# First attention: output turned back one group later, copies and shifts in another order, rings of 5 and 7

## The edit

`back(G)` and `copy_out(G)` move from iteration G+1 of their loops to iteration G+2: `back(G-2)` now stands right behind `turn(4G)` on TensorE, `copy_out(G-2)` right behind `exp(4G)` on ScalarE. `scale_out(G-2)` stays in iteration G on VectorE but moves ahead of the third shift, together with the copy of head 4G-1. ScalarE copies head 4G+2 at the end of its own iteration, behind `exp(4G+3)`, where it did so at the start of the next. The ring of exponentials goes from 6 to 5 heads, that of transposed heads from 6 to 7. The late jobs' copies on VectorE come ahead of its copy of head 4G+1. `back` gets a wait for the scaling of the group before.

```diff
-RING0 = 6
+RING0 = 5
+RING_T0 = 7
...
-        probT = sb("probT", [P, RING0, S], F32)
+        probT = sb("probT", [P, RING_T0, S], F32)
...
                 def copy_turned(n):          # ScalarE, and the same on VectorE
-                    if n >= RING0:
-                        act.wait_ge(s["weighed"], (n - RING0) // 4 + 1)
-                    act.activation(probT[:, n % RING0], turn_ps[n % 2][:], ACT.Copy).then_inc(s["ev_act"], 1)
+                    if n >= RING_T0:
+                        act.wait_ge(s["weighed"], (n - RING_T0) // 4 + 1)
+                    act.activation(probT[:, n % RING_T0], turn_ps[n % 2][:], ACT.Copy).then_inc(s["ev_act"], 1)
...
                 for G in range(GROUPS0 + DRAIN0):        # ScalarE
-                    if G:
-                        copy_turned(4 * G - 2)
                     exp(4 * G)
+                    copy_out(G - 2)
                     exp(4 * G + 1)
                     copy_turned(4 * G)
                     exp(4 * G + 2)
                     for job in late_jobs(G - 1):
                         evict(job)
                     exp(4 * G + 3)
+                    copy_turned(4 * G + 2)
                     for job in early_jobs(G):
                         evict(job)
-                    copy_out(G - 1)
...
                 def back(G):                             # TensorE
                     if 0 <= G < GROUPS0:
                         pe.wait_ge(s["oT_out"], G + 1)
+                        if G:
+                            pe.wait_ge(s["o_part"], G)
                         pe.transpose(o_ps[:, P:2 * P], oT[:, G % 2], c["ident"][:]).then_inc(s["backed"], 1)
...
                     turn(4 * G)
+                    back(G - 2)
                     turn(4 * G + 1)
                     scores(G + 1)
                     turn(4 * G + 2)
...
                     turn(4 * G + 3)
-                    back(G - 1)
                     for job in late_jobs(G):
                         do(job)
...
                 for G in range(GROUPS0 + DRAIN0):        # VectorE
-                    for i in range(4):
-                        shift(4 * G + i)
+                    shift(4 * G)
+                    shift(4 * G + 1)
+                    copy_turned(4 * G - 1)
+                    scale_out(G - 2)
+                    shift(4 * G + 2)
+                    shift(4 * G + 3)
...
-                    scale_out(G - 2)
-                    copy_turned(4 * G - 1)
+                    for job in late_jobs(G - 1):
+                        evict(job)
                     early_piece(G)
                     copy_turned(4 * G + 1)
-                    for job in late_jobs(G - 1):
-                        evict(job)
```

More of the change, by code:

```diff
@@ L733, in weigh @@
                             mm = pe.matmul(o_ps[32 * i:32 * i + 32, 0:P], v[:, b % 2, a, h * D0:h * D0 + D0],
-                                           probT[:, (4 * G + i) % RING0, a * P:a * P + P], start=(a == 0), stop=(a == 3))
+                                           probT[:, (4 * G + i) % RING_T0, a * P:a * P + P], start=(a == 0), stop=(a == 3))
                     mm.then_inc(s["weighed"], 1)
@@ L828, in copy_turned @@
                     dve.wait_ge(s["turned"], n + 1)
-                    if n >= RING0:
-                        dve.wait_ge(s["weighed"], (n - RING0) // 4 + 1)
-                    dve.tensor_copy(probT[:, n % RING0], turn_ps[n % 2][:]).then_inc(s["ev_dve"], 1)
+                    if n >= RING_T0:
+                        dve.wait_ge(s["weighed"], (n - RING_T0) // 4 + 1)
+                    dve.tensor_copy(probT[:, n % RING_T0], turn_ps[n % 2][:]).then_inc(s["ev_dve"], 1)
                 def scale_out(G):
```

## The computation

```python
q = _w8a8_linear(x, wq, bq)                  # quantised; heads of 32
k = cond @ wk.T + bk
v = cond @ wv.T + bv
scores = einsum('bhnd,bhld->bhnl', q, k) * inv_sqrt_d + mask[:, None]
attn = softmax(scores, axis=-1)
o = einsum('bhnl,bhld->bhnd', attn, v)
return _w8a8_linear(o, wo, bo)
```

## Where the time went without the edit

| what | value |
|---|---|
| time, median of 3 runs | 2698.28 us (2697.51 to 2705.16) |
| profiled execution: its time / its span | 2693.96 us / 2692.2 us |
| exponentials of the first attention (L574) | 256, from 46.1 to 486.4 us of the span |
| busy share of the whole span | PE 92%, DVE 64%, ACT 51%, POOL 39% |

### Profiler output for the unedited kernel

One profiled execution on the slowest core, in us unless ns is written; L12 is line 12 of the kernel. 1 busy time (PEld: TensorE's weight loads), 2 busy tenths in 40 slices (PEclk: granted clock), 3 DMA queues, 4 the chain that ended last, 5 costly groups with the idle time before them and its releaser, 6 DMA issues. The chain is left out here.

```text
span 2692.2 us, 45612 instructions
## 1 busy us (share of the span) xinstructions
PE 2473.0 (92%) x15628; PEld 1963.9 (73%) x15628; DVE 1722.4 (64%) x3753; ACT 1385.2 (51%) x3511; POOL 1040.8 (39%) x993
## 2 busy tenths in 40 slices
PE   7899998599997999998899999999999997399994
PEld 4666664377775788887899999899999996255552
DVE  6767688688776666665676666666666665522221
ACT  4777767466664444444655555555555554022221
POOL 3344321356654555655322222222222221155552
PEclk8999999799998999999999999999999998699997
DMA  4101021200103555556711522331141227799997
GB/s 141 48 23 46 26 79 60 82 7 32 55 32 114 192 185 196 179 186 230 215 46 60 173 74 60 120 101 48 56 149 48 56 72 235 226 304 298 300 300 150
DMA packets 221287, 337.01 MB, mean 125 GB/s; under 512 B 23939, under 2 KB 105219, under 8 KB 220547
## 3 DMA queue, kind: packets, MB, share of 16 engines
q1 hardware_dynamic: 203747, 290.70, 33.9%
q0 software_dynamic: 14912, 39.85, 6.5%
q10 hardware_dynamic: 2400, 3.55, 0.4%
HBM read 227.70 MB, written 110.53 MB: 126 GB/s over the span
## 5 line engine op out<-in xcount | busy, mean ns | idle before, releaser
L2176 POOL TENSOR_SCALAR a_prob<-a_prob,a_rinv 128x640 f32<-128x640 f32 (+3 forms) x256 | 253.8, 992 | 700.3 <-DVE a_rinv L2330 700.3
L2320 DVE CUSTOM_DVE_ANT_0 a_prob<-a_s_ps,a_future,a_rs 128x640 f32<-128x640 f32 (+3 forms) x256 | 277.3, 1083 | 224.9 <-PE a_s_ps L139 217.2
L2200 ACT ACTIVATE a_probT<-a_t_ps 128x512 fp32r<-128x512 f32 (+3 forms) x512 | 237.4, 516 | 333.5 <-PE a_t_ps L2250 333.5
L2336 DVE TENSOR_TENSOR a_probT<-a_t_ps,a_probT 128x512 fp32r<-128x512 f32 (+3 forms) x512 | 277.0, 583 | 67.0 <-ACT a_probT L2200 64.3
L2191 ACT ACTIVATE a_prob<-a_prob,a_nb 128x640 f32<-128x640 f32 (+3 forms) x256 | 252.9, 988 | 9.2 <-DVE a_nb L2320 9.2
L137 PE MATMUL a_o_ps<-a_probT,a_v 128*128 128x256 f32 x832 | 245.5, 295 | 0.0
L139 PE MATMUL a_o_ps<-a_probT,a_v 128*128 128x256 f32 x832 | 233.0, 280 | 0.0
L138 PE MATMUL a_o_ps<-a_probT,a_v 128*128 128x256 f32 x832 | 232.3, 279 | 0.0
L2250 PE MATMUL a_t_ps<-kept_ident,a_prob 128*128 128x128 f32 x1664 | 225.0, 274 | 2.0 <-POOL a_prob L2176 2.0
L2250 PEld LDWEIGHTS a_t_ps<-kept_ident,a_prob 128*128 128x128 f32 x1664 | 194.0, 141 | 24.4 <-POOL a_prob L2176 2.1
L716 PEld LDWEIGHTS a_bank<-kept_ident,a_prob 128*128 128x128 f32 x1024 | 113.3, 144 | 122.0 <-ACT a_prob L574 91.8
(11 more groups left out here) (308 smaller groups left out, 6578.9 us busy)
## 6 DMA issues: line engine op xcount, KB each, us to landing
expert_ring<-in_w_gate SPq DMA_DIRECT2D x64, 384.0 KB, 18.8
expert_ring<-in_w_up SPq DMA_DIRECT2D x64, 384.0 KB, 19.6
expert_ring<-in_w_down SPq DMA_DIRECT2D x64, 384.0 KB, 23.0
l_q_hi<-p_turned SPq DMA_DIRECT2D x64, 256.0 KB, 2.4
l_q_lo<-p_turned SPq DMA_DIRECT2D x64, 256.0 KB, 2.1
h_split<-l_q_hi SPq DMA_DIRECT2D x62, 256.0 KB, 3.1
h_split<-l_q_lo SPq DMA_DIRECT2D x62, 256.0 KB, 3.8
l_v_hi<-p_vs SPq DMA_DIRECT2D x32, 256.0 KB, 2.3
```

The costliest lines, as they stand in the source:

```text
L2176: pool.tensor_scalar(prob[:, k % 4, 0:w], prob[:, k % 4, 0:w], rinv[:, k % 4:k % 4 + 1], 1.0, ALU.mult, ALU.mult).then_inc(s["weighted"], 1)
L2200: act.activation(probT[0][:, pair % 2, i * 4:i * 4 + n, k % 2], t_ps[i][:, 0:n * P].rearrange("p (m n) -> p m n", n=P), ACT.Copy).then_inc ...
L2320: dve.tensor_tensor_reduce(prob[:, k % 4, 0:w], s_ps[:, k % 2, 0:w], future[:, M1 - w:M1], rs[:, u, h:h + 1], 3.0e38, ALU.add, ALU.min, nb ...
L2336: dve.tensor_tensor(probT[1][:, pair % 2, i * 4:i * 4 + n, k % 2], t_ps[i][:, 0:n * P].rearrange("p (m n) -> p m n", n=P), probT[0][:, pai ...
```

## A guess before measuring

The prediction took TensorE to limit most of the first attention; 1.5 us new idle less 0.34 us won, 1.15 us net over 48 groups, gave 2698 + 55 = 2753 us, between 2725 and 2792 (slower 0.91).

## On the chip

The kernel now needs 1.4% more time.

| | time, median (us) | ratio to before (95% interval) | exponentials of the first attention (us of the span) | between first and last |
|---|---|---|---|---|
| before | 2697.9 (2692.19 to 2705.16, 4 runs) | | 46.1 to 486.4 | 440.3 |
| changed | 2738.48 (2726.93 to 2745.06, 4 runs) | 1.0145 (1.0122 to 1.0168) | 47.2 to 525.9 | 478.7 |

The change made the kernel 1.45% slower. The first attention alone became 38.4 us longer; its 64 groups went from 6.88 to 7.48 us each. Behind the last of these exponentials the profiled executions took 2205.8 us before and 2210.4 us after, a difference of 0.2%.

The account below looks back on a forecast made before the run.

Parts of the forecast that it names:

- The path from `back` to the scores: First attention: next scores wait behind `back`, the scaling, third and fourth shift; 1.99 us from start of `back` to scores.
- TensorE's idle time per group: First attention: TensorE stands idle some 1.5 us in every group where it was the limit, waiting to start scores.
- the turn behind `back`: TensorE, first attention: `turn(4G+1)`, its only work during the wait, about 0.50 us by the distance from a turn to `back`.
- the first 48 groups: First attention, groups carrying jobs for the next sequence: net loss of 1.15 us each, 55 us together.
- What the change gives back: First attention: ScalarE's output copy leaves the path between two groups' exponentials, winning at most TensorE's idle 0.34 us a group.
- The other outcome that was named: First attention: shifts do not delay scores, all 64 groups win 0.34 us, total 2676 us; faster given 0.06.
- The last 16 groups: End of the first attention: few jobs and spare time on TensorE, so no change.
- the argument: First attention: the new idle time, some 1.5 us a group, comes in every group where TensorE was the limit.
- A lower clock: TensorE: a lower granted clock, with TensorE less busy, would add to the forecast time; no size given.

## Review

### Why the prediction was right in its direction and path, and off in its sum

**The cause.** The change is slower because it put VectorE's scaling of the output of group G-2 ahead of the third and fourth shift of group G (a shift adds the mask and finds the largest of one score tile), while it moved `back`, the transposition that the scaling waits for, behind the late jobs and `turn(4G)` on TensorE. The next scores need the four score banks, which the fourth shift frees. So TensorE waited for a path that began on TensorE itself, late in the same iteration: 68.6 us of waiting ahead of the scores in the first attention, where there had been none. With the scaling moved behind the fourth shift, and all else of the change kept, the wait was 4.7 us and the kernel took 2671.3 us against 2695.8 us before. With the new order on VectorE but `back` at its old place the wait was 7.2 us and the time 2688.6 us. So neither half costs; the two together do. The forecast had this path, and the direction follows from it.

**The path from `back` to the scores was forecast at 1.99 us.** It measured 1.93 us in one group of the changed kernel (222.71 to 224.64 us). Its parts can be read one by one in the trace of before: start of `back` to start of scaling, scaling, two shifts, the reading of the largest. With only the fourth shift behind the scaling it was 1.33 us in one group (215.73 to 217.06), 0.60 us less, and the total came to 2698.8 us.

**TensorE's idle time per group was forecast at 1.5 us: too long, and this is the term that made the sum too high.** It was 1.22 us in that group and 1.12 us on the mean of 61 waits. What was mis-sized is what TensorE does meanwhile: the prediction took 0.50 us for the turn behind `back`, the distance from one start to the next; by the records `back` and that turn keep TensorE busy from 222.71 to 223.42, 0.71 us. A gap is counted from the end of what runs last, not from its start plus a pitch. In the first 48 groups, for which 72 us of new waits were forecast, they were 55.1 us.

**What the change gives back was forecast at no more than 0.34 us a group, 16 us in 48 groups.** That bound held: in these groups the wait ahead of the turns (TensorE's transposition of one head) fell by 13.9 us (21.3 to 7.4). Its source was only in part the one named, ScalarE's copy of the output, which waited 47.8 us for the weighing before and 0.5 us after. Over all 64 groups the wait ahead of the turns fell by 24.5 us (41.6 to 17.1); the part of it put down to ScalarE's exponentials fell by 18.2 us (31.3 to 13.1), that put down to VectorE's copies of turned heads by 7.3 us (9.5 to 2.2). With VectorE's new order alone, ScalarE's copy still waited 42.9 us for the weighing, and yet the wait ahead of the turns was down to 28.5 us. How much of the rest belongs to that copy, to ScalarE's other copies or to the rings was not tried one by one.

**The other outcome that was named, 2676 us if the shifts do not hold the scores up, came about in a variant.** With the scaling moved behind the fourth shift the kernel took 2671.3 us, and its exponentials span 24.7 us less than before. That the price was so near may be luck in part: 10.0 us of the 24.7 lie in the first 16 groups, where the granted clock was 0.96 in that execution and 0.93 before.

**The last 16 groups were forecast unchanged: wrong, though small.** They waited 13.5 us ahead of the scores as well, and won 10.6 us ahead of the turns; from first to last exponential they took 105.4 us where they had taken 100.0. By 16 groups the change cost 4.9, 13.2, 14.9 and 5.4 us, where 18.4, 18.4, 18.4 and 0 were forecast. The middle two stretches, in which TensorE had been idle least before, paid most, as the argument had it. The first paid 4.9 us although its new waits less its gain were 10.2 us (16.2 less 6.0), because its matmuls were also busy some 5 us less, at a higher granted clock:

```profile
46.00:170.00 124.00, 110.97 (x1113) 76.90 (x1113) 92.67 (x264) 84.48 (x207) 53.68 (x69) 0.93 0.09 31
```

```profile
46.00:176.00 130.00, 105.86 (x1103) 74.59 (x1105) 91.03 (x257) 84.78 (x206) 52.50 (x68) 0.97 0.08 30
```

These are the first 16 groups before and after: the matmuls' busy time is 110.97 and 105.86 us, the granted clock 0.93 and 0.97. How much of that belongs to the change and how much to the single execution stays open.

**A lower clock was named as a risk.** It did not come: over the first attention the granted clock was 0.97 before and 0.98 after, though TensorE was idle twice as long (43.5 and 89.4 us).

**The sum.** For the first 48 groups 72 us of new waits less 16 us were forecast, some 55 us; by the waits they measured 55.1 less 13.9, 41.2 us, and by the exponentials' span 33.0 us. The last 16 groups, forecast at nothing, added 5.4 us to the span. The whole kernel became 40.6 us slower (2697.9 to 2738.5). So the length of the idle time is the main error; the shorter matmuls in the first 16 groups and the cost of the last 16 are smaller, and partly cancel each other.

The Trainium skill, in "PSUM — Partial Sum Buffer", section "Engine vs sequencer instructions", says that the queues of ScalarE, VectorE and GpSimd are strictly first in, first out. The trace agrees: in one group of the changed kernel the third shift used scores that had been finished since 217.96 us, and started only at 223.29, behind the start of the scaling ahead of it at 223.08.

The Trainium skill, in "Perfetto Trace Analysis", section "Optimization Strategy", says that the same gap repeated on the engine that should be saturated can mean too little buffer space for the next tile. Here the repeated gap of about 1.2 us, 68.6 us in all, was a wait for score banks; but an order of work that frees them in time, the scaling behind the fourth shift, brought it to 4.7 us in all without another bank.

### What to carry to other kernels

When a consumer is moved later on one in-order engine and its follower is moved earlier on another, trace the loop through both: here a result that TensorE produced in mid-iteration came to stand ahead of the work that frees TensorE's next buffers. In this kernel it paid to put the work that frees a scarce buffer ahead of the work that only drains a result. Before a reordering is judged as a whole, try it with each line at its old place: one call, VectorE's scaling, two lines further down turned 40.6 us lost into 24.5 us won.

### What the runs showed that was not expected

VectorE's new order alone, with `back` at its old place, was faster than before by 0.29% (2688.6 against 2695.8 us). TensorE's wait ahead of the turns fell from 41.6 to 28.5 us in it; the 9.5 us that it had waited there for VectorE's copy of a turned head are gone, as the row of that run shows:

```profile
L716 PE MATMUL a_bank<-kept_ident,a_prob 128*128 128x128 f32 x1024 | 159.1, 285 | 28.5 <-ACT a_prob L574 27.3
```
